# Graph attention in four layers: row scores for the maximum alone, transposed scores for the exponentials

**Profile.** The page is one execution under the profiler, slowest core; times in us unless marked ns, Lnnn a source line. Parts: engine busy times, 40 slices in busy tenths (PEclk is TensorE's granted clock), DMA queues, the critical chain, the costliest instruction groups (busy, mean ns, idle before and its releaser), DMA issues. The chain is left out here.

```text
span 157.7 us, 3436 instructions; the slowest of 8 cores (155.6 to 157.7 us)
## 1 busy us (share of the span) xinstructions
PE 131.6 (83%) x1132; PEld 108.3 (69%) x1132; DVE 112.8 (72%) x230; ACT 110.7 (70%) x400; POOL 79.8 (51%) x93
## 2 busy tenths in 40 slices
PE   6079999899928997689985999689988997948982
PEld 1059897679725895569963996569866986736760
DVE  0055396799591869667995979767868787958974
ACT  3040969999935769359882889459975996995770
POOL 2007105994599536945469246955253525567300
PEclk9956999999996899999999999999999999999999
DMA  4899910000000000000000000000000000200005
GB/s 87 156 376 380 277 80 0 0 2 6 0 0 0 4 0 0 0 4 4 0 0 0 4 2 0 4 0 2 0 4 0 0 4 0 69 2 0 4 0 200
DMA packets 2705, 6.59 MB, mean 42 GB/s; under 512 B 256, under 2 KB 1408, under 8 KB 2560
## 3 DMA queue, kind: packets, MB, share of 16 engines
q1 hardware_dynamic: 2544, 6.29, 12.9%
q10 hardware_dynamic: 144, 0.08, 0.3%
HBM read 5.32 MB, written 1.05 MB: 40 GB/s over the span
## 5 line engine op out<-in xcount | busy, mean ns | idle before, releaser
L1161 POOL TENSOR_TENSOR att<-att,rsum 128x512 f32<-128x512 f32 (+1 forms) x32 | 33.9, 1059 | 42.8 <-DVE rsum L953 42.8
L702 ACT ACTIVATE att<-att,negmax 128x128 f32<-128x128 f32 x128 | 49.8, 397 | 1.8 <-DVE negmax L945 1.8
L702 ACT ACTIVATION_READ_ACCUMULATOR att<-att,negmax 128x1 f32 x128 | 24.9, 195 | 0.0
L710 ACT COPY attT<-AT 128x1024 f32<-128x1024 f32 x16 | 16.2, 1013 | 8.6 <-PE AT L409 8.6
L314 PE MATMUL bank_a<-small,X 128*128 128x128 f32 x56 | 9.8, 302 | 13.0 <-POOL X L1199 5.8
L945 DVE TENSOR_REDUCE negmax<-att 128x8 f32<-128x1024 f32 (+1 forms) x17 | 19.4, 1148 | 0.0
L409 PE MATMUL AT<-small,att 128*128 128x128 f32 x128 | 16.9, 275 | 2.8 <-POOL att L1161 2.7
L314 PEld LDWEIGHTS bank_a<-small,X 128*128 128x128 f32 x56 | 6.7, 151 | 18.1 <-POOL X L1199 7.2
L393 PE MATMUL SC<-KBD,QT 64*128 64x256 f32 x128 | 18.6, 409 | 0.2 <-DVE att L936 0.2
L409 PEld LDWEIGHTS AT<-small,att 128*128 128x128 f32 x128 | 14.2, 141 | 4.3 <-POOL att L1161 4.3
L393 PEld LDWEIGHTS SC<-KBD,QT 64*128 64x128 f32 x128 | 11.2, 187 | 3.6 <-issue 2.8
(11 more groups left out here) (183 smaller groups left out, 354.9 us busy)
## 6 DMA issues: line engine op xcount, KB each, us to landing
w_raw<-in_weights SPq DMA_DIRECT2D x1, 1280.0 KB, 14.8
w_raw<-in_weights SPq DMA_DIRECT2D x4, 256.0 KB, 8.7
row_all<-in_rows SPq DMA_DIRECT2D x1, 770.5 KB, 12.4
X<-in_x SPq DMA_DIRECT2D x1, 768.0 KB, 11.2
out<-X SPq DMA_DIRECT2D x3, 256.0 KB, 2.5
ADJ<-in_adj SPq DMA_DIRECT2D x1, 512.0 KB, 9.8
fc_raw<-in_fc_rev SPq DMA_DIRECT2D x1, 512.0 KB, 10.0
X<-in_x SPq DMA_DIRECT2D x1, 256.0 KB, 7.9
```

What stands on the lines that cost most here:

```text
L702: ins = nc.scalar.activation(att[:, j, s, :], att[:, j, s, :], ACT.Exp, bias=negmax[:, j, s:s + 1], accum_out=asum[:, j, s:s + 1])
L710: nc.scalar.copy(attT[:, j, :, :], AT[:, :, :]).then_inc(at_done, 1)
L1161: nc.gpsimd.tensor_tensor(att[:, j, part, :], att[:, j, part, :], rsum[:, j, part].unsqueeze(2).broadcast_to([P, part.stop - part.start, N ...
```

**Old kernel.**

| what | before |
| --- | --- |
| device time, median of 2 (lowest, highest) | 160.98 us (160.55, 161.41) |
| profiled execution, its own time | 159.45 us |
| its span, slowest core (all cores) | 157.7 us (155.6 to 157.7) |
| TensorE matmul busy | 131.6 us, 83%, 1132 instructions |
| TensorE weight load busy | 108.3 us, 69% |
| VectorE busy | 112.8 us, 72%, 230 instructions |
| ScalarE busy | 110.7 us, 70%, 400 instructions |
| GpSimd busy | 79.8 us, 51%, 93 instructions |

**Reference program.**

```python
def L0(x, adj, ...):                      # attention, 8 heads of 32
    q, k, v = (x @ W.T + b for each)      # split into heads
    logits = einsum('bhqd,bhkd->bhqk', q, k) / sqrt(32)
    logits = logits + log(clip(adj, 1e-8))[:, None]
    out = softmax(logits) @ v
    out = out @ Wo.T + bo
    return layer_norm(x + out) * gamma + beta
def L1(feats, adj, ...):                  # masked, one head
    p = feats @ fc_w.T + fc_b
    logits = q(p) + k(p).T                # one number for each node
    masked = leaky_relu(logits + (1 - adj) * -1e9)
    return softmax(masked) @ p + feats
def L2(x, adj, ...):                      # attention, 8 heads of 32
    scores = q k / sqrt(32) + a_i + c_j + b_g + log(adj + 1e-9)
    return softmax(scores) @ v + x
def L3(feats, adj, ...):                  # masked, as L1
```

**Change tried.** A new kernel with the same pairs, split products and masked stages. Features are loaded already transposed and stay so through all layers (XT, XH, XL); the row form is made again only where a layer norm or the last layer needs it. The adjacency is loaded in both orders. Queries and keys are multiplied head by head over 32 rows, four row groups for four heads, once in row order for the maximum of each row and head, and once in transposed order. The negated maxima are transposed and added to the transposed scores in PSUM by products with a selector. One exponential serves four blocks, straight from PSUM; GpSimd multiplies it by the transposed adjacency (clipped, or with the small constant added) in place of the added logarithm. The result is already transposed for the product with the values. Sums come from products with ones, the inverse from a logarithm and an exponential on ScalarE with one correction step on VectorE. The key gate of layer 2 enters the row scores by products, too. Every engine's calls are listed one by one instead of by a loop.

```diff
-        def pe_scores(pe, n, j):
...
-                    mm = nc.tensor.matmul(SC[:, at:at + HPR, :], QT[feats, m, part], KBD[feats, m, :, part],
-                                          start=True, stop=True)
...
-            for s in range(H):
-                mm = nc.tensor.transpose(AT[:, s, :], att[:, j, s, :], ident)
...
+        def pe_scores(pe, n):
...
+                for j in BOTH:
+                    for c in (CH, CL):
+                        for r in range(R4):
+                            of = slice(r * DK, (r + 1) * DK)
+                            nc.tensor.matmul(SC[:, r, j * PN:(j + 1) * PN], spread32[of, :],
+                                             c[of, j, :].unsqueeze(1).broadcast_to([DK, KT, N]),
+                                             start=(j == 0 and c is CH), stop=False)
+            for j in BOTH:
+                part = slice(j * N, (j + 1) * N)
+                for m in range(KT):
+                    at = (j * KT + m) * N
+                    for r in range(R4):
+                        of = slice(r * DK, (r + 1) * DK)
+                        mm = nc.tensor.matmul(SC[:, r, at:at + N], QT[of, b, m, part], KK[of, b, m, part],
+                                              start=(not gated and at == 0), stop=(at == 3 * N))
+            mm.then_inc(s_ready, 1)
...
+        def pe_scores_t(pe, n):
+
+            pe.wait_ge(mt_done, n + 1)
...
+            for jm in range(JM):
+                for r in range(R4):
+                    of = slice(r * DK, (r + 1) * DK)
+                    nc.tensor.matmul(SC[:, r, jm * N:(jm + 1) * N], sel[of, jm:jm + 1].broadcast_to([DK, P]), nmT[of, :],
+                                     start=(jm == 0), stop=False)
+            for jm in range(JM):
+                j, m = jm // KT, jm % KT
+                part = slice(j * N, (j + 1) * N)
+                for r in range(R4):
+                    of = slice(r * DK, (r + 1) * DK)
+                    mm = nc.tensor.matmul(SC[:, r, jm * N:(jm + 1) * N], KK[of, b, m, part], QT[of, b, m, part],
+                                          start=False, stop=(jm == JM - 1))
+            mm.then_inc(st_ready, 1)
+
+        def pe_sums(pe, n, j, b):
...
+            for r in range(R4):
+                mm = nc.tensor.matmul(o[r * DK:(r + 1) * DK, :, :], ones[:, :], E[:, n % 2, j, r, :, :], start=True, stop=True)
...
         def act_exps(act, n, j, hf):
...
-            for s in range(hf * HALF, (hf + 1) * HALF):
-                ins = nc.scalar.activation(att[:, j, s, :], att[:, j, s, :], ACT.Exp, bias=negmax[:, j, s:s + 1],
-                                           accum_out=asum[:, j, s:s + 1])
-            ins.then_inc(exp_half, 1)
...
+            nc.scalar.activation(E[:, n % 2, j, part, :, :].rearrange("p r m n -> p r (m n)"),
+                                 SC[:, part, j * PN:(j + 1) * PN], ACT.Exp, bias=bias).then_inc(exp_done, 1)
...
+        def act_seeds(act, n, js):
...
+            nc.scalar.activation(seed[:, part], ln_sum[:, part], ACT.Exp, bias=zero_col[:, :], scale=-1.0)\
+                .then_inc(seed_done, len(js))
...
-            nc.vector.tensor_tensor(att[:, j, :, :], SC[:, :, :], edges.unsqueeze(1).broadcast_to([P, H, N]),
-                                    ALU.add).then_inc(sum_done, 1)
...
+        def dve_max(dve, n):
+            dve.wait_ge(s_ready, n + 1)
+            nc.vector.tensor_reduce(negmax[:, :, :, :].rearrange("p r j m -> p r (j m)"),
+                                    SC[:, :, :].rearrange("p r (c n) -> p r c n", c=JM), AX.X, ALU.max, negate=True)\
+                .then_inc(max_done, 1)
...
+        def dve_out(dve, n, js, b):
...
+            nc.vector.scalar_tensor_tensor(B[:, b:b + len(js), 0:D], B[:, b:b + len(js), D:2 * D], 2.0, pair_part(o_seed, js),
+                                           ALU.subtract, ALU.mult).then_inc(o_done, len(js))
...
+        def pool_weigh(pool, n, j, hf):
...
+            e = E[:, n % 2, j, 2 * hf:2 * hf + 2, :, :].rearrange("p r m n -> p (r m) n")
+            nc.gpsimd.tensor_tensor(e, e, edge[:, f, g, :].unsqueeze(1).broadcast_to([P, 2 * KT, N]), ALU.mult)\
+                .then_inc(mul_done, 1)
```

More of the change, by code:

```diff
@@ L179, in build @@
[L179 to L193, removed]
+        SC = ctx.enter_context(nc.psum_tensor("SC", [P, R4, 4 * N], FP32))
+        B = ctx.enter_context(nc.psum_tensor("B", [P, 4, 2 * D], FP32))
+        load_xt = [sem(f"load_xt_{p}") for p in range(PAIRS)]
@@ L263, in out_bank, with halves @@
[L263 to L274, removed]
+        def halves(o):
+            return o.rearrange("p (m n) -> p m n", m=KT)
@@ L519, in pe_masked_spread @@
-        def pe_masked_spread(pe, m, js):
-            t = m + MASKED_AFTER
+            wait(pe, exp_done, 4 * n)
+            gated = layer_of(n) == 1
+            b = n % 2
+            if gated:
+                pe.wait_ge(ch_done, pair_of(n) + 1)
+                pe.wait_ge(cl_done, pair_of(n) + 1)
+                pe.wait_ge(const_set, 5)
+                for j in BOTH:
+                    for c in (CH, CL):
[4 more added lines that the diff above has]
+                                             start=(j == 0 and c is CH), stop=False)
@@ new lines, in pe_sums, with pe_attend @@
+        def pe_sums(pe, n, j, b):
+            pe.wait_ge(mul_done, 4 * n + 2 * j + 2)
+            pe.wait_ge(const_set, 5)
+            o = halves(B[:, b, D:2 * D])
+            for r in range(R4):
+                mm = nc.tensor.matmul(o[r * DK:(r + 1) * DK, :, :], ones[:, :], E[:, n % 2, j, r, :, :], start=True, stop=True)
+            mm.then_inc(sums_ready, 1)
+        def pe_attend(pe, n, j, b):
+            pe.wait_ge(v_done, n + 1)
+            pe.wait_ge(mul_done, 4 * n + 2 * j + 2)
+            o = halves(B[:, b, 0:D])
+            for m in range(KT):
+                for r in range(R4):
+                    h = m * R4 + r
+                    mm = nc.tensor.matmul(o[r * DK:(r + 1) * DK, m, :], V[:, n % 2, j, h * DK:(h + 1) * DK],
+                                          E[:, n % 2, j, r, m, :], start=True, stop=True)
+            mm.then_inc(pv_ready, 1)
@@ new lines, in pe_project_out, with pe_transpose_z @@
+        def pe_project_out(pe, n, b):
+            pe.wait_ge(w_hi_done[WO], 1)
+            pe.wait_ge(w_lo_done[WO], 1)
+            pe.wait_ge(oh_done, 2 * n + 2)
+            pe.wait_ge(ol_done, 2 * n + 2)
+            for j in BOTH:
+                mm = by_rows(B[:, b, j * D:(j + 1) * D], OH, OL, j, WO, D)
+            mm.then_inc(out_ready, 1)
+        def pe_transpose_z(pe, n, b):
+            pe.wait_ge(z_done, 2 * n + 2)
+            for m in range(KT):
+                for j in BOTH:
+                    mm = nc.tensor.transpose(B[:, b, m * PN + j * N:m * PN + (j + 1) * N], Z[:, j, m * P:(m + 1) * P], ident)
+            mm.then_inc(zt_ready, 1)
@@ new lines, in pe_transpose_x3, with pe_rows @@
+        def pe_transpose_x3(pe, n, b):
+            pe.wait_ge(x3t_done, 2 * (pair_of(n) + 1))
+            for j in BOTH:
+                for m in range(KT):
+                    mm = nc.tensor.transpose(B[:, b, j * D + m * P:j * D + (m + 1) * P],
+                                             XT[:, pair_of(n), m, j * N:(j + 1) * N], ident)
+            mm.then_inc(xr_ready, 1)
+        def pe_rows(pe, b):
+            pe.wait_ge(load_w[WO], 16)
+            pe.wait_ge(load_small, 16)
+            o = B[:, b, :]
+            for t in range(KT):
+                nc.tensor.matmul(o[:, D:2 * D], bcol[:, B_V0, t:t + 1].broadcast_to([P, P]), w_raw[:, WO, t, :],
+                                 start=(t == 0), stop=False)
+            for t in range(KT):
+                nc.tensor.matmul(o[:, D + t * P:D + (t + 1) * P], bcol[:, B_O0, t:t + 1].broadcast_to([P, P]), ident,
+                                 start=False, stop=False)
+            for t in range(KT):
+                mm = nc.tensor.matmul(o[:, t * P:(t + 1) * P], bcol[:, B_FC[1], t:t + 1].broadcast_to([P, P]), ident,
+                                      start=False, stop=(t == KT - 1))
+            mm.then_inc(rows_ready, 1)
@@ new lines, in pe_gates @@
+        def pe_gates(pe, b):
+            pe.wait_ge(load_fc, 16)
+            pe.wait_ge(load_small, 16)
+            o = B[:, b, :]
+            for f in range(2):
+                for m in range(KT):
+                    for t in range(KT):
+                        nc.tensor.matmul(o[:, 8 * f + 2 * m:8 * f + 2 * m + 2], fc_raw[:, f, t, m * P:(m + 1) * P],
+                                         qkw[:, f, t, :], start=(t == 0), stop=(t == KT - 1))
+                for t in range(KT):
+                    mm = nc.tensor.matmul(o[:, 8 * f + 4:8 * f + 6], bcol[:, B_FC[f], t:t + 1].broadcast_to([P, P]),
+                                          qkw[:, f, t, :], start=(t == 0), stop=(t == KT - 1))
+            mm.then_inc(gates_ready, 1)
@@ new lines, in pe_masked_transpose, with pe_masked_attend @@
```

(147 more changed lines are left out.)

1763 lines of the change are left out of this document (892 added, 871 removed).

**Forecast.** TensorE was taken to bound the kernel: about 129 us of its work plus 12 to 13 us idle made a span of about 141.5 us, and 2.5 us outside it gave 144 us, range 132 to 158.

**Outcome.** Run time went down by 2.6%.

The new kernel is faster, by 2.6%: 155.97 us (median of 11 runs, 155.06 to 156.9) against 160.68 us for the kernel before (median of 10 runs on the same chips). The ratio is 0.9735, with a 95% interval of 0.9688 to 0.9782. Forecast were 144 us.

What follows compares the result with a forecast made beforehand.

Steps and rivals of the forecast that it cites:

- TensorE's sum: TensorE's busy time over the whole kernel: 131.6 us less 41.5 leaving plus 38.5 coming, about 129 us.
- the pace of wide weight loads: Scores' 32-row products at 87 ns each: 44.5 us for 512 records, about 167 us in all; slower by over 2%: 0.13.
- ScalarE's relief: ScalarE loses most of 49.8 + 24.9 us and 16.2 us of copies, gains 32 exponentials of 0.6 us and some 20 us.
- The first term: On ScalarE, most of 49.8 + 24.9 us of small exponentials and reads of their sums was to go.
- The small work: New small calls on ScalarE were to give back some 20 us of its savings.
- The step that failed: TensorE fed nearly without gaps in the middle, with 12 to 13 us of idle time in the span.
- the time outside the span: Time of the kernel not in the traced span, put at 2.5 us.
- The reason given: The scores' one buffer is held about 10 to 12 us an item, under TensorE's 14 to 15.
- the waits of before: TensorE's 26 us idle in the old kernel: about 12 at start and end, 14 between items, for VectorE and ScalarE.

**Why the direction was right and the size was not.**

**The cause.** The new kernel took 4.7 us less, and not 17, because TensorE's work stayed as it was, 131.6 us in both, and because its waits were mostly exchanged for others: in the middle 120 us it idled 13.4 us before and 9.8 us after. No engine's work sets the span by itself. TensorE's own order is one way to the end; the way from the scores over VectorE's maximum, ScalarE's exponentials and GpSimd's multiplication is another of nearly the same length, and the two wait for each other. The cuts show it. In the new kernel 16 us less of TensorE's products gave 2.0 us, the multiplication by the adjacency on a quarter (25.6 us of GpSimd) 4.4 us, the maximum over half of each row (8.6 us in its calls) 2.6 us, and all three together 15.4 us, not 9.0.

Why it got faster at all is less firmly shown. In the trace, the exponentials left the way that sets the end. Before, 128 of them and the reads of their sums kept ScalarE busy for 52.4 us and stood on that way for about 30. Now 32 wide ones take 20.6 us. In the kernel before, leaving out the sums of the exponentials and half of each maximum, with nothing else changed, gave 3.4 us, most of the 4.7, though both were cut at once and the interval is 1.0 to 3.3%. A second cause stands beside it, and no run tried it alone: the kernel before also idled 8.1 us in the middle before its feature transposes, mostly waiting for GpSimd's last step of the layer norm, and the new kernel has no such step before its products. The cut of exponentials and maxima left this wait as it was (8.3 us).

**TensorE's sum held.** The prediction had 129 us; measured were 128.3 to 131.7 on the eight cores, 131.6 on the slowest. The 32-row products ran at 38 ns a record, near the 42 ns taken from the attend products, and took 19.6 us for both passes; at 87 ns, the pace of wide weight loads, by which the kernel would have got slower, they would have taken 44.5 us. For this the Trainium skill, "TensorE: Matmul & The Clock Gate", section "Part 3: Packing small matmuls — row/col tiling", says that a weight load overlaps products in flight when it targets another row group; the trace agrees, 256 loads of the row scores are busy for 8.7 us beside 9.9 us of products.

**ScalarE's relief was sized at twice what came.** The prediction took off 49.8 us of exponentials, 24.9 us of reads of their sums and 16.2 us of copies, and added 19 us of wide exponentials and some 20 us of small work, which makes about 50 us less. ScalarE fell by 24.8 us. The first term was wrong: the reads run beside the exponentials, and the two together were busy for 52.4 us, not 74.7; other work ran beside them too. The small work did grow by 20 us (47.7 to 68.1 us, all but the exponentials, their reads and the copies). VectorE fell by 11.5 us, forecast were some 15. GpSimd was to stay near 80 us and went to 85.8, each multiplication at 1.29 us and not the 1.06 us of the old scaling.

**The step that failed** is the one from the relief to TensorE's idle time: "TensorE should be fed nearly without gaps in the middle: I expect 12 to 13 us of idle time". It was 22.7 us, 9.8 of them in the middle, and that is 10 of the 12 us by which the forecast was off; 2.6 more are TensorE's sum, and the time outside the span was 0.7 us shorter than forecast. The reason given was that an item holds the scores' one buffer for 10 to 12 us, under TensorE's 14 to 15, so that it could never wait. The hold itself was 10.3 to 14.6 us in seven of the eight items and 22.5 us in one, and the reason compares two totals. The maximum can't start before the scores, nor the multiplication before an exponential that stands behind other work in ScalarE's written order, and TensorE's order has products in between that need just those results: at 63.6 us transposed scores were ready, and the first multiplication for them started at 70.5. The runs showed what this way is worth: with the maximum halved and the multiplication quartered the new kernel took 151.2 us, and TensorE idled 18.5 us, 7.0 of them in the middle. So about 4 of the 10 us of idle time that were not foreseen hang on these two engines' calls; for the rest the record shows the waits, but no run that takes them away alone. The prediction also had the waits of before at the wrong place: it named VectorE and ScalarE, and in the middle TensorE waited longest for GpSimd, before the feature transposes. That the direction came out right is thus owed in part to a wait that the prediction hadn't seen. The Trainium skill, "Perfetto Trace Analysis", section "Identifying the Most-Contended Engine", has the engine with the highest occupancy improved first, and holds matmul busy time for a poor measure of TensorE's headroom. The runs here differ with the first: 16 us off TensorE, which has the highest busy time by its products (85%) and by its weight loads (72%), gave 2.0 us, and 25.6 us off GpSimd, at 56%, gave 4.4 us. The second no run here tests.

**The clock** took a small part. Over the cores of all runs that the ratios use, the mean granted clock was 0.972 and 0.976 in two sets of the kernel before and 0.970 in the new one. Among the new kernel's 88 cores a hundredth less of it went with 0.4 us more, among those of the kernel before with 0.7 us, so the difference is worth less than 0.5 us, an estimate. The spread costs more. In the profiled run the cores that had 0.945 and 0.986 took 154.3 and 150.5 us with the same work, and the metric is the slowest: the slowest core took 154.2 us in the mean and the median core 151.8, where before it was 159.2 to 159.6 against 157.8 and 157.9. The median core gained 6.0 us. No run changed the clock alone, so this share is argued, not shown. That the order of the calls, rather than the new stages as such, makes the waits wasn't tried either: no run reordered them.

**What to carry to other kernels.**

Before you credit a cut of one engine, ask how long the next way is; here four engines were 51 to 85% busy, and single cuts of 9 to 26 us gave 2.0 to 4.4 us, since the next way was hardly shorter. Test it by cutting each engine's work alone and then all together: more than the sum says that the ways lie side by side. Measure a buffer's holding time item by item, since one of eight was twice the others here. Even a time below the pace of an item doesn't prove that nobody waits for it; look for the place where the result is ready and its reader starts late, since written orders on two engines can hold each other up with both half idle.

**What the runs showed of the hardware.**

Some of VectorE's smallest calls were among its slowest. The new kernel around 92.5 us, GpSimd and VectorE:

```profile
92.42 2.52 POOL L1331 TENSOR_TENSOR E<-E,edge 128x512 f32<-128x512 f32 x2
...
92.49 1.24 DVE L1082 SCALAR_TENSOR_TENSOR nmean<-mv,rstd 128x2 f32<-128x2 f32 x1 [1.09 <-POOL rstd L1345]
```

Two elements a partition took 1.24 us beside a GpSimd call of about 1.26 us; the fastest of the four such calls took 0.15 us. With the GpSimd calls cut to 0.46 us their mean went from 0.97 to 0.45 us, and in the new kernel two of these calls stood on the way to the end, for about 2.5 us together. The Trainium skill, "SBUF — State Buffer", section "Who interferes with whom", says that a VectorE instruction with two SBUF inputs and a GpSimd instruction that reads SBUF exclude each other for the whole instruction; by that rule a tiny call costs what is left of the other one, and the trace agrees.

The reads of the accumulated sums cost less than their busy time: 24.9 us in the group, but the exponentials followed one another at 389 ns with them and at 318 ns without (49.8 and 40.7 us for 128), 9 us in all.

A cut of TensorE's work can cost clock. With 16 us of products less in the new kernel, the mean granted clock over three runs fell from 0.970 to 0.955, and the lowest core had 0.921, where the new kernel's lowest in eleven runs was 0.939. The same cut in the kernel before took the mean from 0.976 to 0.967. In the new kernel one fall, at 66 us, came right after TensorE had stood still for 1.30 and 0.61 us. At the lower level, 1.2 GHz, products of 256 columns followed one another every 0.21 us; those of 258 columns right behind them, at 2.4 GHz, every 0.12 us.
